# A state-space mixer on one core: norms taken in pairs of groups, output tiles spread over four units

**Trace summary.** One profiled execution on the slowest core, in us unless ns is written; L12 is line 12 of the kernel. 1 busy time (PEld: TensorE's weight loads), 2 busy tenths in 40 slices (PEclk: granted clock), 3 DMA queues, 4 the chain that ended last, 5 costly groups with the idle time before them and its releaser, 6 DMA issues. The chain is left out here.

```text
span 3424.3 us, 65006 instructions
## 1 busy us (share of the span) xinstructions
PE 2903.3 (85%) x24200; PEld 2432.8 (71%) x24200; DVE 2152.8 (63%) x3306; ACT 1598.0 (47%) x2771; POOL 1068.8 (31%) x1247
## 2 busy tenths in 40 slices
PE   0665568898889888988898889967999999999999
PEld 0664447777667766776677667744888888888888
DVE  7875769887888788878887888845322322322331
ACT  2114547665666566656665666635222322322321
POOL 3552224454445444544454445431001000000100
PEclk9999779999999999999999999978999999999999
DMA  2048522232222222322232222222000000000000
GB/s 57 0 61 227 171 79 87 90 100 72 75 91 100 72 75 91 99 72 75 90 100 72 75 91 100 81 97 90 14 24 16 13 14 26 13 14 26 14 13 13
DMA packets 86302, 230.26 MB, mean 67 GB/s; under 512 B 10400, under 2 KB 28320, under 8 KB 85792
## 3 DMA queue, kind: packets, MB, share of 16 engines
q1 hardware_dynamic: 83744, 217.92, 20.5%
q10 hardware_dynamic: 2304, 8.42, 0.6%
HBM read 179.25 MB, written 47.06 MB: 66 GB/s over the span
## 5 line engine op out<-in xcount | busy, mean ns | idle before, releaser
L911 PE MATMUL m_pi<-m_xn,w_hi 128*128 128x257 f16 x4608 | 798.9, 278 | 51.8 <-ACT m_acc L1047 33.3
L911 PE MATMUL m_pi<-m_xn,w_lo 128*128 128x257 f16 x2304 | 636.1, 276 | 0.0
L911 PEld LDWEIGHTS m_pi<-m_xn,w_hi 128*128 128x128 f16 x4608 | 444.5, 99 | 143.6 <-ACT m_acc L1047 42.0
L1209 DVE SCALAR_TENSOR_TENSOR m_acc<-m_xb,m_cw,m_acc 128x257 f32<-128x257 f32 x960 | 437.9, 525 | 98.3 <-ACT m_acc L1047 98.2
L1227 DVE TENSOR_TENSOR_SCAN m_dec<-m_dec,m_ident 128x386 f32<-128x386 f32 x512 | 444.7, 931 | 62.2 <-DMA m_dec<-scratch_a 61.2
L1648 ACT ACTIVATE f_sg<-f_pg,ws_ug 128x257 f32<-128x257 f32 x256 | 122.1, 477 | 733.1 <-PE f_pg L1563 733.0
L1700 DVE SCALAR_TENSOR_TENSOR f_mid<-f_pu,ws_ug,f_sg 128x257 f32<-128x257 f32 x256 | 124.3, 486 | 443.1 <-PE f_pu L1563 443.1
L1563 PE MATMUL f_pg<-f_x,ug_hi 128*128 128x257 f16 x2048 | 357.9, 275 | 16.9 <-issue 9.9
L1563 PE MATMUL f_pu<-f_x,ug_hi 128*128 128x257 f16 x2048 | 356.3, 275 | 0.0
L1317 POOL TENSOR_TENSOR m_tailx<-m_xs,m_tailw 128x2 f32<-128x2 f32 x128 | 24.5, 191 | 883.1 <-DVE m_yg L1260 791.8
L911 PE MATMUL m_pi<-m_yn_hi,o_hi 128*128 128x257 f16 x1024 | 282.6, 276 | 5.5 <-POOL m_yn_lo L1335 5.5
(11 more groups left out here) (227 smaller groups left out, 6057.9 us busy)
## 6 DMA issues: line engine op xcount, KB each, us to landing
m_dec<-scratch_a SPq DMA_DIRECT2D x128, 772.0 KB, 4.3
p_wst<-in_W_in SPq DMA_DIRECT2D x16, 576.0 KB, 5.5
p_hb<-scratch_h SPq DMA_DIRECT2D x16, 514.0 KB, 6.8
scratch_xn<-p_xsp ACTq DMA_DIRECT2D x16, 514.0 KB, 5.3
m_xn<-scratch_xn SPq DMA_DIRECT2D x16, 514.0 KB, 4.3
m_hb<-scratch_h SPq DMA_DIRECT2D x32, 257.0 KB, 3.9
scratch_h<-m_h SPq DMA_DIRECT2D x32, 257.0 KB, 3.6
f_h<-scratch_h SPq DMA_DIRECT2D x16, 514.0 KB, 4.8
```

Of the source, the lines that this page charges most:

```text
L911: ins = nc.tensor.matmul(dst, w(k), x(k), start=k == 0 and m == 0, stop=k == k_tiles - 1 and m == 2)
L1209: STT(out=acc[:, slot, j, :], in0=xb[:, slot, j, k:k + L], scalar=cw[:, c + j, k:k + 1], in1=acc[:, slot, j, :], op0=ALU.mult, op1=ALU.add ...
```

**Old kernel.**

| what | value |
|---|---|
| time, median of three | 3428.8 us |
| profiled execution, its own time | 3425.89 us |
| its span | 3424.3 us |
| TensorE busy (matmul) | 2903.3 us, 85% of the span |
| VectorE busy | 2152.8 us, 63% |
| ScalarE busy | 1598.0 us, 47% |
| GpSimd busy | 1068.8 us, 31% |
| one batch of the mixer, three taken at 1125.6 to 1467.6 us | 114 us |
| the same 114 us, from 1240 to 1354 us: TensorE, VectorE, ScalarE, GpSimd busy | 98.96, 93.12, 72.07, 50.66 us |

**Reference program.**

```python
# H, P, G, S = 32, 64, 8, 32   D_SSM = 2048
zxbcdt = (hidden_states @ W_in + b_in) * mup_vector
z, xBC, dt = ...
xBC = silu(conv(xBC) + conv_b)                # depthwise, 4 taps
x, Bm, Cm = ...                               # 32 heads of 64, 8 groups of 32
dt = softplus(dt + dt_bias)
a = exp(dt * -exp(A_log))
states = associative_scan(combine, (a, dt * x * Bh), axis=1)[1]
y = einsum('blhps,blhs->blhp', states, Ch) + D_param * x
y = y.reshape(Bb, Ll, D_SSM) * silu(z)
yg = y.reshape(Bb, Ll, G, D_SSM // G)
var = mean(yg * yg, axis=-1, keepdims=True)   # one per token and group
y = (yg * rsqrt(var + EPS)).reshape(Bb, Ll, D_SSM) * norm_w
return y @ W_out + b_out
```

**Patch.**

- Two groups share one norm. Their squares are kept until both are there; four matmuls with 32 columns of ones write the sums of two groups and two halves of the tokens into four quarters of the partitions, in one tile of 129 columns. There is one square root and one reciprocal per pair, on 128x129. The result goes to DRAM (four rows) and comes back broadcast to all partitions by two loads. `yg` has eight slots instead of four, since a group now waits longer before it is split.
- The output projection does one tile in each of units 3 to 6 instead of two in units 2 and 3; the residual is loaded, added and stored by tile.
- The splits into f16 parts (`high`, `low`) are done for two groups at a time, in units 7, 0, 1 and 2.
- B is kept as one 128x257 tile per half (`bs`), and its product takes 32 partitions at `tile_position`, instead of four tiles filled up with zeros: one Silu instead of four per batch; the tail's product becomes four instructions instead of one.
- SyncE's list per unit begins with the next `xn` and the decays; the norm's broadcast, the residual, the tail's `dt` and the weight pieces come behind. The sums of the weight pieces move from units 2 and 5 to units 3, 5 and 7. `dt_tail` is loaded batch by batch.

```diff
-    STEP = 5 * GROUPS + 8
+    STEP = 45
+    FIRST = (8, 12, 16, 20, 25, 29, 34, 38)
+    LATER = (0, 4, 9, 13, 19, 24, 30, 35)
+    def sums(b, g):
+        return g % 2 == 1 and not (static(b) and b == 0 and g == 1)
+    def settles(b, g):
+        return g % 2 == 0 and not (static(b) and b == 0 and g < 4)
-    def out_half(b, g):
-        return g - 2 if g in (2, 3) and not (static(b) and b == 0) else None
+    def tiles(g):
+        return 2 if g == GROUPS - 1 else 1
+    def duo(b, g):
+        return 4 * b + (g - 3) // 2
+    def out(b, g):
+        return 5 if g % 2 else 4
+    def out_tile(b, g):
+        return g - 3 if 3 <= g <= 6 and not (static(b) and b == 0) else None
+    def splits(b, g):
+        if g == GROUPS - 1:
+            return 8 * b
+        return 8 * (b - 1) + 2 + 2 * g if g < 3 and not (static(b) and b == 0) else None
...
-        bz = sb("m_bz", [P, 2, 4, L])
+        bs = sb("m_bs", [P, 2, L])
...
-        yg = sb("m_yg", [P, 4, 2, L])
-        sq = sb("m_sq", [P, 2, L])
-        sd, rs = sb("m_sd", [P, L]), sb("m_rs", [P, L])
+        yg = sb("m_yg", [P, GROUPS, 2, L])
+        sq = sb("m_sq", [P, 3, L])
+        sd, rs = sb("m_sd", [P, L1]), sb("m_rs", [P, 2, L])
...
-        load_at, store_at = {0: 0, 1: 1, 4: 2}, {3: (0, 1), 6: (2,)}
+        load_at, store_at = {2: (0, 1), 5: (2,)}, {4: 0, 6: 1}
...
+            def broadcast_rs(b, k):
+                count = 8 * b + (2 * k + 1)
+                sp.wait_ge(normed, count)
+                sp.wait_ge(rs_done, count)
+                sp.dma_start(scratch["rs"], sd[0:P:32, :]).then_inc(rs_out, 16)
+                sp.wait_ge(rs_out, 64 * b + 16 * (k + 1))
+                rows = scratch["rs"].rearrange("(e h) n -> h e n", h=2)
+                sp.dma_start(rs[:, :, 0:L1], rows[0].partition_broadcast(P)).then_inc(rs_in, 16)
+                sp.dma_start(rs[:, :, L1:L], rows[1][:, 1:L1].partition_broadcast(P)).then_inc(rs_in, 16)
...
+                    if Mamba.sums(b, g):
+                        broadcast_rs(b, Mamba.duo(0, g))
+                    if g == 0:
+                        if not (static(b) and b == 0):
+                            load_h(b - 1, 0)
+                            load_h(b - 1, 1)
+                    if g == 1 and not (static(b) and b == 0):
+                        store_piece(b - 1, 2)
+                    if 4 <= g <= 7 and not (static(b) and b == 0):
+                        store_h1(b - 1, g - 4)
+                        if g < 6:
+                            load_h(b - 1, g - 2)
+                    if g == 2 and not last(b):
+                        load_tail(b + 1)
                     if g in store_at:
-                        for j in store_at[g]:
-                            store_piece(b, j)
-                    if g in load_at:
-                        load_piece(b, load_at[g])
+                        store_piece(b, store_at[g])
+                    for j in load_at.get(g, ()):
+                        load_piece(b, j)
...
-            def norm(tile, q, n):
-                pe.wait_ge(sq_summed, n + 1)
+            def norm(tile, q, w, count):
+                pe.wait_ge(sq_summed, 2 * w + 2)
                 pe.wait_ge(tile_free, tile - PB + 1)
-                nc.tensor.matmul(pi[q][:, 0:L], ones_g[:, :], sq[:, 0, :], start=True, stop=True).then_inc(tile_full, 1)
+                for e in range(2):
+                    for h in range(2):
+                        rows = slice(32 * (2 * e + h), 32 * (2 * e + h) + 32)
+                        ins = nc.tensor.matmul(pi[q][rows, 0:L1], ones_g[:, :], sq[:, e, P * h:P * h + L1],
+                                               start=True, stop=True)
+                ins.then_inc(tile_full, count)
...
-                        if Mamba.out_half(b, g) is not None:
-                            out_project(tile + Mamba.OUT, q + Mamba.OUT, b - 1, Mamba.out_half(b, g))
+                        if Mamba.out_tile(b, g) is not None:
+                            out_project(tile + Mamba.out(b, g), (q + Mamba.out(b, g)) % PB, b - 1, Mamba.out_tile(b, g))
...
-                for r in range(4):
-                    rows = slice(SD * r, SD * r + SD)
-                    ins = A(bz[rows, :, r, :], acc[rows, 1, :, :], ACT.Silu)
-                ins.then_inc(activated, 1)
+                A(bs[:, :, :], acc[:, 1, :, :], ACT.Silu).then_inc(activated, 1)
...
-                nc.vector.reciprocal(rs[:, :], sd[:, :]).then_inc(rs_done, 1)
+                nc.vector.reciprocal(sd[:, :], sd[:, :]).then_inc(rs_done, 2)
...
-            def normalise(n, s):
-                pool.wait_ge(rs_done, n + 1)
+            def normalise(n, s, w):
+                pool.wait_ge(rs_in, 32 * w + 32)
                 pool.wait_ge(squared, n + 1)
-                TT(yg[:, s, :, :], yg[:, s, :, :], bcast(rs[:, :], 1, 2), ALU.mult).then_inc(normed, 1)
+                TT(yg[:, s, :, :], yg[:, s, :, :], bcast(rs[:, s % 2, :], 1, 2), ALU.mult).then_inc(normed, 1)
...
+                    if Mamba.settles(b, g):
+                        w = Mamba.duo(b, g - 1)
+                        normalise(u - 4, (g - 4) % 8, w)
+                        normalise(u - 3, (g - 3) % 8, w)
+                    split = Mamba.splits(b, g)
+                    if split is not None:
+                        for e in range(2):
+                            low(split + e, (2 + 2 * g) % 8 + e if g < 3 else e)
+                    if g in (3, 5, 7):
+                        sum_tiles(b, g // 2 - 1, (IT, KT, KT)[g // 2 - 1], (0, 8, 12)[g // 2 - 1])
```

More of the change, by code:

```diff
@@ L796, in mamba_phase @@
         small_in, consts, setup = sem("small_in"), sem("consts"), sem("setup")
-        xn_in, h_in, h1_out = sem("xn_in"), sem("h_in"), sem("h1_out")
+        xn_in = sem("xn_in")
+        h_in, h1_out = ([sem(f"{x}{i}") for i in range(2)] for x in ("h_in", "h1_out"))
         ident_there = sem("ident_there")
@@ L838, in _, with load_h, store_h1, load_tail @@
             decays(0, 0, 0, 0)
[L840 to L848, removed]
+            def load_h(b, j):
+                if not (static(b) and b == 0 and j < 2):
+                    sp.wait_ge(h1_done, 4 * b + j - 1)
+                sp.dma_start(hb[:, j % 2, :], scratch["h"][b][:, j, :]).then_inc(h_in[j % 2], 16)
+            def store_h1(b, j):
+                sp.wait_ge(h1_done, 4 * b + j + 1)
+                sp.dma_start(scratch["h1"][b][:, j, :], h1[:, j % 2, :]).then_inc(h1_out[j % 2], 16)
+            def load_tail(b):
+                if not (static(b) and b == 0):
+                    sp.wait_ge(tailw_done, 2 * b)
+                sp.dma_start(tail_dt[:, :], scratch["dt_tail"].rearrange("b h o -> b (h o)")[b].partition_broadcast(P)
+                             ).then_inc(tail_in, 16)
+            load_tail(0)
             def piece(b, j):
@@ L888, in batch @@
                             decays(u + 1, b + 1, 0, 0)
+                    if Mamba.sums(b, g):
+                        broadcast_rs(b, Mamba.duo(0, g))
+                    if g == 0:
+                        if not (static(b) and b == 0):
+                            load_h(b - 1, 0)
[8 more added lines that the diff above has]
+                        load_tail(b + 1)
                     if g in store_at:
-                        for j in store_at[g]:
-                            store_piece(b, j)
-                    if g in load_at:
-                        load_piece(b, load_at[g])
+                        store_piece(b, store_at[g])
+                    for j in load_at.get(g, ()):
+                        load_piece(b, j)
             batches(sp, batch)
[L896 to L901, removed]
+            store_piece(NB - 1, 2)
+            broadcast_rs(NB, -1)
+            load_h(NB - 1, 0)
+            load_h(NB - 1, 1)
+            for j in range(KT):
+                store_h1(NB - 1, j)
+                if j < 2:
+                    load_h(NB - 1, j + 2)
+            for j in range(2):
+                sp.wait_ge(h1_out[j], 16 * 2 * NB)
             for j in range(3):
@@ L947, in heads, with out_project @@
                 ins.then_inc(heads_done, 1)
-            def norm(tile, q, n):
-                pe.wait_ge(sq_summed, n + 1)
+            def norm(tile, q, w, count):
+                pe.wait_ge(sq_summed, 2 * w + 2)
                 pe.wait_ge(tile_free, tile - PB + 1)
-                nc.tensor.matmul(pi[q][:, 0:L], ones_g[:, :], sq[:, 0, :], start=True, stop=True).then_inc(tile_full, 1)
-            def out_project(tile, q, b, half):
+                for e in range(2):
[4 more added lines that the diff above has]
+                ins.then_inc(tile_full, count)
+            def out_project(tile, q, b, j):
                 pe.wait_ge(lo_done, 8 * b + 8)
                 pe.wait_ge(hi_done, 8 * b + 8)
[L957 to L963, removed]
+                pe.wait_ge(tile_free, tile - PB + 1)
+                cols = slice(j * P, j * P + P)
```

(147 more changed lines are left out.)

106 lines of the change are left out of this document (39 added, 67 removed).

**After the run.** Faster: a run takes 2.6% less time than it did.

The kernel took 3337.15 us, the median of four runs (3333.22 to 3341.56), against 3428.18 us for the kernel before beside it: a ratio of 0.9738, 95% interval 0.9721 to 0.9754, so 2.6% faster. The forecast was 3300 us, 3245 to 3375 us. The profiled execution took 3333.22 us, its span 3331.1 us.

The account below looks back on a forecast made before the run. Stretches limited alternately by TensorE (output projection) and VectorE (units behind it) were taken to bound the batch; 7.9 us plus 1 to 2 us made 9 us per batch, 135 us over fifteen, less a few: 3300 us, between 3245 and 3375 us.

Parts of the forecast that it names:

- the 105 forecast: Mixer's loop: a batch, repeating every 114 us, falls by 9 us to about 105 us, still over TensorE's 99 us.
- the sum: Per batch of the mixer's loop: 7.9 us from VectorE's lighter work plus 1 to 2 us from moved tiles, 9 us in all.
- the largest term of the sum: Norms in the mixer's loop: VectorE loses 10.5 us of reciprocals per batch, some 7.9 us of it reaching the path.
- the spreading: Output projection, one tile in four units instead of two in two: tiles partly hide in TensorE's slack, 1 to 2 us per batch.
- Six of eight units are VectorE's, so 7.9 of its 10.5 us reach the path: Mixer's units: VectorE limits about six of eight, so some 7.9 us of its 10.5 us saved per batch should count.
- The window that was read as VectorE's: Units behind the output projection: VectorE full, TensorE busy 5.37 of 7 us, some 2.4 us of slack per unit.
- the detour: Norm's store and two broadcast loads per pair, each some 4 us, with a unit's time before GpSimd needs them.
- The forecast's other side: Half the detour, 4 us, bare in each of four pairs: 16 us per batch against 10.5 saved, about 3515 us; slower 0.07.
- Fifteen steady batches: Mixer's loop: fifteen steady batches give 135 us in all, and the longer ends take back a few.

**Why the prediction was right, and by which terms.**

The time lay in the range, the direction was right and a steady batch took 105.9 us for the 105 forecast. That the batch came out so close was luck: of the 8.2 us that it lost, 5.1 us go with TensorE's loop and its pause, which the sum did not hold (with TensorE's loop written out in both kernels a batch falls from 109.2 to 106.1 us, by 3.1 us), and the largest term of the sum hardly paid.

**The main cause.** About half of the 89 us is the end of a pause at TensorE's loop, and the rest hangs on the output projection, one tile in each of four units. With TensorE's loop written out, the kernel before fell from 3426.1 to 3370.5 us, and the kernel after only from 3337.2 to 3328.4 us: the lead that is left is 42 us. With the output tiles put back by twos, all else as after, the kernel took 3396.5 us, 59 us more than after, so without the spreading nothing of that lead was left. The 59 us is not a share of the 89: it was measured next to the other changes, and by twos this kernel also ran part of a full unit at a lower granted clock (0.92 where the kernel before had 1.00). Nor do units 2 to 6 alone hold the lead: with the loops written out they gained 1.6 us a batch and unit 7 gained 2.5 us, while units 0 and 1 lost 1.1 us. How much of unit 7's gain is B's single tile with its one Silu, the splits that moved or SyncE's new order was not tested; none of the three was put back alone.

**The pause at the loop was not in the sum at all.** In the kernel before, TensorE stood 5.4 us at the jump to the next batch (5.3 to 6.3 us over twelve turns), 3.3 us of them after its last input was there, and then ran at the lower of its two clocks: the granted clock was 0.65, so partly 1.2 GHz, in the 7 us from 1239.7 us, behind a wait of 5.67 us, and its first pair of multiplies there took 0.59 us instead of 0.38. Written out, a batch fell from 114.2 to 109.3 us. The trace of before held the sign of it, 52.2 us of "issue" waits in 1000 us ahead of one single multiply, and where the loop had ended the same multiply came 2.2 us behind TensorE's last one. The Trainium skill, "Runtime: NRT & Kernel Launch", section "Instruction fetch mechanics", says that a taken branch to a target outside the fetched window "forces a DMA fetch of the target page before execution can continue". The traces agree for both kernels: in a turn of the loop nine blocks of 16 KB of instructions are fetched, with the loop written out six or seven, and TensorE's first multiply came 2.4 to 3.2 us after the start of the last fetch, which by its place is the jump's. But only the kernel before pays. There another fetch starts as TensorE stops, the last one follows 3.0 to 4.1 us behind it, and TensorE stands through both. In the kernel after the first starts while TensorE still works and the last as it stops to wait for VectorE's product, and it restarts 0.3 us behind that product. With 112 instructions put ahead of the loop of the kernel before, the first fetch came under TensorE's work too and the pause went from the jump, yet that kernel took 3417.0 us, 0.2% less, an interval that still holds no change: what took the time back is open. The clock was not won back by the change: in the kernel after TensorE still waits 2.5 to 2.9 us there, and the unit behind it ran at a granted clock of 0.86, before 0.84.

**"Six of eight units are VectorE's, so 7.9 of its 10.5 us reach the path" was wrong.** With the reciprocals of the kernel before cut from 257 to 4 columns, 12.7 us less work in a batch, a batch lost 1.5 us. The window that was read as VectorE's (1338 to 1345 us) lies in unit 7, the way into the next batch, and does not stand for the others: VectorE was busy 60% of unit 0, all of units 1 and 6, 76% of unit 4 and 95% of unit 5. And an engine can be full and not be the limit: with the shorter reciprocals its wait for the decays' load rose from 36.2 to 85.0 us in 1000 us, its wait for GpSimd's gate from 3.1 to 17.3 us. A unit is held to some 10 us by a ring through several engines: heads on TensorE, the load of the next decays into the buffer that they free (4.3 us), scan, weighing and convolution on VectorE, Silu on ScalarE, transposition, projection and heads again. Each link is in the traces; that the ring as a whole sets the 10 us is argued from them, not shown by a run that breaks it.

**The spreading was under-sized.** It was counted as 1 to 2 us per batch, and putting the tiles back by twos costs 3.7 us (109.5 against 105.8 us a batch with the paired norms). A unit with no tile lasts 9 to 10.8 us though TensorE is mostly not full; one with one tile lasts 13.7 to 15.2 us, and TensorE is full in three of the four. So the first tile costs a unit 3.3 to 4.8 us (units 5 and 6: 14.01 against 9.17 us, 13.65 against 10.40 us) and hides the rest of its 5.1 us in slack; the second adds 5.3 to 5.7 us (units 4 and 3: 18.99 against 13.66 us, 20.94 against 15.24 us).

**The pairing itself is worth little.** With single norms, the tiles one by one and TensorE's loop written out, the kernel took 3341.6 us; paired 3328.4 us, so 13 us less, or 19 us by the ratios. The gain sits in five of thirteen batches, where with single norms TensorE's granted clock fell to 0.80 to 0.84 in unit 3 and the unit took about 3 us longer; in the other eight a batch took as long as with pairs. It also gave something back. At the end of the last batch the way through DRAM lies bare. The kernel after, last pair of norms: VectorE's reciprocal, SyncE's store of it, and GpSimd's product behind the loads:

```profile
2154.64 0.96 DVE L1326 RECIPROCAL m_sd<-m_sd 128x129 f32<-128x129 f32 x1 [16.74 <-ACT m_sd L1157]
...
2155.68 0.50 SPq L909 DMA_DIRECT2D scratch_rs<-m_sd  x1
...
2161.74 2.40 POOL L1385 TENSOR_TENSOR m_yg<-m_yg,m_rs 128x514 f32<-128x514 f32 x2 [7.68 <-DMA m_rs<-scratch_rs]
```

From the reciprocal's end to the product are 6.1 us, and from the last batch's first multiply to the feed-forward's first load 207.7 us instead of 197.4 (198.0 us with single norms). Inside the loop the detour showed no wait, as forecast. The forecast's other side, a detour that lies bare and a time of 3515 us, set the whole 10.5 us of VectorE against it; with the 7.9 us that the forecast itself let through, its sum gives some 3550 us.

**Fifteen steady batches were too many.** Batches 0 and 1, written out in both kernels, gained 2.1 us and lost 0.6 us, batch 14, which leaves the loop, gained 4.5 us; only twelve gained the 8.2 us. That makes 104 us, and 3 us at the start; the mixer's end gave back 10 us and the feed-forward, whose code is the same, 3 us, which is the 93 us between the two spans.

**What to carry to other kernels.**

A unit's full engine is its limit only if what follows could start earlier: look at what the next instruction would wait for (here a load and another engine's product) before counting a saving. When each unit has a latency that no engine fills, put the movable dense work into many units in small pieces and not into few: here putting it back into two units cost 59 us. Read a wait that nothing releases, in front of one instruction and once per turn of a loop, as a cost of the loop, and write the loop out once before crediting a change with its going. A saving can also be a stretch at the higher clock: compare the granted clock unit by unit before naming the work that went.

**What the hardware showed that was not expected.**

- The jump of TensorE's loop cost 3.2 to 4.3 us beyond its inputs and about 5 us a batch with the clock behind it, in one kernel, and nothing visible in a near twin, whose jump fetches instructions too but in time that TensorE waits anyhow. Writing out that one engine's loop took 1.7% off the kernel before.
- VectorE's convolutions were slower where GpSimd worked beside them: twelve took 7.08 us in the way into the next batch before, while GpSimd ran three operations between 1340.6 and 1343.9 us, and 5.24 us after, with GpSimd waiting from 1294.2 us. In the whole kernel before, the 863 of the 960 convolution instructions with no GpSimd operation beside them took 0.48 us on average, the 48 wholly beside one 0.92 us. The Trainium skill, "GPSIMD Engine Reference", section "Specifications", names VectorE's instructions with two SBUF inputs among those that contend with GpSimd. These have two and the trace agrees, though no run here takes GpSimd's work away alone.
- A reciprocal of 128x129 took 0.96 us, one of 128x257 1.76 us.
